# A graph layer pair on one core: eleven of 800 gather chunks per layer moved from GpSimd's indirect transfers to single-row transfers issued by SyncE

## The chip, the cores and the metric

The kernel runs on one core of a Trainium2 chip. The metric is device time in microseconds (us) of one execution, median of the runs shown. The core has five sequencers that matter here: TensorE (PE), VectorE (DVE), ScalarE (ACT), GpSimd (POOL) and SyncE (SP, which only issues DMAs and waits). Sixteen DMA engines serve all of them.

## The reference, cut to what matters

```python
h = relu(layernorm(x))                      # x is 6250 x 512, float32
x = x + segment_sum((h @ W0)[src] * edge_weight[:, None], dst, 6250)      # 106250 edges, sorted by dst
h = relu(layernorm(x))
support = h @ W1
agg = segment_sum(support[src] * edge_weight[:, None], dst, 6250)
x = x + (relu(agg + b) + h)
```

Among the 106250 edges are 6250 self-loops (node to itself), which the kernel computes apart.

## The kernel before, in words

The sum over the edges is taken before the product with the weights, since both are linear. In a first stage (about 109 us) the kernel computes h for the first layer and writes it to DRAM as `h_dram[0]`: one row of 2 KB per node, 512 float16 values and 512 float16 remainders. In the same stage it builds tables of the edges: `idxT` holds, for each of 800 chunks (columns) of 128 edges, the source node of each edge.

Then each of two layers (`for l in range(2)`) goes through 50 blocks of 16 chunks. A block is four groups (`q`) of four chunks (`c`).

- **POOL** gathers. For each chunk it issues one `indirect_dma_start` (L586), which fetches 128 rows of `h_dram[l]` by the node numbers in `idx_now` (a block's 16 columns of `idxT`, copied by DVE) into one of the 16 slots of `rows`. A slot is free again once the same group of the block before has been summed (the wait on `s_sum` ahead of each group).
- **PE** sums. `add_up(bl, q)` (L868) waits for each chunk's rows (`s_rows`) and multiplies the placed edge weights with them, two matmuls of 128x512 float16 per chunk, and increments `s_sum` after each group. `fold_up` (L886) then turns the sum of the group before, and DVE adds it into `aggT` (L1325). `project` (L843) multiplies a finished tile of 128 nodes with the layer's weights. In the first layer `loops_first` (L896, raises `s_la`) and `loops_second` (L905) add the self-loops.
- **DVE** and **ACT** place the weights, copy the sums out of PSUM, and finish each tile: residual, and in the first layer the norm and h for the second layer.
- **SP** moves the tiles, in program order. In the first layer, per tile (`one_tile`): wait for the finished tile, store h (L385) and y (L390); wait for `s_la`, load the x rows of a later tile for its self-loops (`xl`, L380); wait for the y store, and load the x rows of the tile after next (`xt`, L376). The `xl` rows are wanted by ACT in the middle of the next block, as are the `xt` rows by DVE. In the second layer it is one store of the output (L395) and one load of y (L376) per tile. There is one tile per block, and the tile stored lags the blocks by two to three.

`with pool.If(flag == 1)` and its like on the other engines select this path for inputs whose edges are spread evenly over the nodes; the other path, by single chunks, is for any input.

The lines that set the order are these, and SP's are in `one_tile`:

```python
for q in range(GB):                                    # POOL, L580 on
    pool.wait_ge(s_sum, START + g + 1 - GB)
    for c in range(GC):
        pool.indirect_dma_start(out=rows[:, k, :], ...)
```

Of the kernel before, what the change touches and what calls it, by code (L numbers as in the profile page):

```python
# [23 lines left out]
def gnn_kernel(nc, x, src, dst, edge_weight, w_first, w_second, bias, out):  # L24
# [5 lines left out]
    P = 128  # L30
# [33 lines left out]
    WHOLE = E // P  # L64
    GEN = WHOLE + 1
    TABLES, SPLIT = 2, 16
    assert ROUNDS * XB == STEPS and ROUNDS == 6 and STEPS * LN == TILES - 1
# [13 lines left out]
    with ctx:  # L81
        def sb(name, shape, dt):
            return ctx.enter_context(nc.sbuf_tensor(name, shape, dt))
# [4 lines left out]

        h_dram = [nc.dram_tensor(f"h{l}_dram", (N, 2 * D), f16, kind="Internal").ap() for l in range(2)]
        y_dram = nc.dram_tensor("y_dram", (N, D), f32, kind="Internal").ap()  # L90
        sum_dram = nc.dram_tensor("sum_dram", (N + P, D), f32, kind="Internal").ap()
# [5 lines left out]
        relT = sb("relT", [P, CHUNKS + AHEAD * GC], f32)  # L97
        w3 = sb("w3", [P, CHUNKS + AHEAD * GC, 3], bf16)
        idx_now = sb("idx_now", [P, 2, BLOCK], i32)
        wmat = sb("wmat", [P, 2, KD, D], f32)  # L100
# [159 lines left out]
        s_aggr_go = sem("vector_may_aggregate")  # L260
        s_idx = sem("indices_staged")
        s_rows = [sem(f"rows_gathered{k}") for k in range(BLOCK)]
        s_places = sem("places_copied")
# [64 lines left out]
        def _(sp):  # L328
# [79 lines left out]

            def layer(l, loops_out):
                load(l, 0, 0)  # L410
# [4 lines left out]
                if loops_out:  # L415
# [35 lines left out]
            with sp.If(flag == 1):  # L451
                for l in range(2):
                    layer(l, l == 0)
            with sp.Else():
# [5 lines left out]
        def _(pool):  # L460
# [112 lines left out]
            with pool.If(flag == 1):  # L573
                for l in range(2):
                    h_ready(l)
                    with pool.Fori(0, BLOCKS // 2) as i:
                        for m in range(2):
                            bl = 2 * i + m
                            pool.wait_ge(s_idx, l * BLOCKS + bl + 1)
                            for q in range(GB):  # L580
                                g = l * GROUPS + bl * GB + q
                                pool.wait_ge(s_sum, START + g + 1 - GB)
                                before_indexed()
                                for c in range(GC):
                                    k = q * GC + c
                                    pool.indirect_dma_start(  # L586
                                        out=rows[:, k, :], out_offset=None, in_=h_dram[l][:, :],
                                        in_offset=bass.IndirectOffsetOnAxis(ap=idx_now[:, m, k:k + 1], axis=0),
                                    ).then_inc(s_rows[k], 16)
            with pool.Else():  # L590
                for l in range(2):
# [226 lines left out]
        def _(pe):  # L818
# [40 lines left out]
            with pe.If(flag == 1):  # L859
                for l in range(2):  # L860
                    def add_up(bl, q):
                        g = l * GROUPS + bl * GB + q
                        pe.wait_ge(s_hot3, START + g + 1)
                        pe.wait_ge(s_evac, START + g - 1)
                        for c in range(GC):
                            pe.wait_ge(s_rows[q * GC + c], 16 * (l * BLOCKS + bl + 1))
                            for part_ in range(2):
                                last = nc.tensor.matmul(  # L868
                                    ps[:, q % 2, :], hot3[:, q, c, :],
                                    rows[:, q * GC + c, part_ * D:(part_ + 1) * D],  # L870
                                    start=(c == 0 and part_ == 0), stop=(c == GC - 1 and part_ == 1))
# [44 lines left out]

                    def body(i, last=False, begin=False):
                        for m in range(2):
# [6 lines left out]
                            for q in range(GB):  # L925
                                if ends and q == 2:
                                    project_at_once(TILES - 2, GROUPS - GB + 1)
                                add_up(bl, q)
                                if (q or m) and not (ends and q == 3):
# [13 lines left out]
                    for i in range(LAG):  # L943
                        body(i, begin=i == 0)
                    with pe.Fori(LAG, BLOCKS // 2 - 1) as i:
                        body(i)
                    body(BLOCKS // 2 - 1, last=True)

# [511 lines left out]
```

## Time and profile before

| | |
|---|---|
| median of 3 runs | 2161.17 us (2160.83 to 2164.91) |
| profiled execution | 2157.44 us |
| its span, first to last instruction | 2155.8 us |
| PE, POOL, DVE, ACT busy | 1766.2, 1597.1, 1015.8, 522.1 us |
| granted TensorE clock, mean | 0.890 |
| mean busy share of 16 DMA engines in the first layer, in the second | 0.83, 0.78 |

The profiled execution lies 1.6 us outside its span. The share of busy time is an average over the whole span. A span on POOL in this profile is the building of one indirect transfer, not the transfer: that is done by the DMA engines. Matmuls are pipelined, so that a busy PE is not a PE at its peak. DMA issues of SP stand as SPq, and take time on SP's sequencer; the transfer itself lands later.

### The profile page before, as it was taken

How to read it: one execution, taken by the hardware profiler on the slowest of the kernel's cores; microseconds unless marked ns; L12 is line 12 of the kernel's file. 1: busy time of each engine (PE TensorE's matmuls, PEld its weight loads, DVE VectorE, ACT ScalarE, POOL GpSimd, SP SyncE). 2: the span in 40 equal slices, each digit the busy share in tenths (PEclk: the TensorE clock that was granted, in tenths of full speed). 3: DMA queues.
4: the chain of work that ended last, by engine and by line, in shares of the span. 5: the costliest groups of instructions: out<-in, count | busy, mean ns of one | idle time of the engine just before them, and what ended most of it. 6: DMA issues, size and time to landing. Idle time of an engine off the chain costs nothing.

```text
span 2155.8 us, 32113 instructions
## 1 busy us (share of the span) xinstructions
PE 1766.2 (82%) x8238; PEld 1021.1 (47%) x8238; DVE 1015.8 (47%) x3261; ACT 522.1 (24%) x850; POOL 1597.1 (74%) x1683
## 2 busy tenths in 40 slices
PE   0168899899899899889886888878888888888887
PEld 0034555555555555555553444444444444544444
DVE  8765656555555555555552333333333233333333
ACT  5624222232233232323221111111111111111111
POOL 7777777777777777777756777777777777777775
PEclk9999989899899899999997888888898898888989
DMA  7688888888888888888866777777777777777775
GB/s 267 232 257 246 259 258 268 259 265 260 260 265 256 261 262 261 262 259 260 264 201 198 230 239 230 240 239 229 239 239 239 230 240 238 230 239 239 231 239 172
DMA packets 188082, 525.94 MB, mean 244 GB/s; under 512 B 32107, under 2 KB 34501, under 8 KB 188053
## 3 DMA queue, kind: packets, MB, share of 16 engines
q0 software_dynamic: 128000, 419.53, 64.9%
q1 hardware_dynamic: 60053, 106.08, 13.9%
q8 instruction: 12, 0.20, 0.0%
q14 instruction: 17, 0.14, 0.0%
HBM read 474.26 MB, written 51.20 MB: 244 GB/s over the span
## 4 chain that ended last, share of the span: by engine, by line
POOL 31%; PE 24%; issue 22%; DMA 14%; DVE 5%; ACT 1%; DVEq 1%; POOLq 0%; SPq 0%; ACTq 0%
POOL rows L586 31%; DMA rows<-h_dram,idx_now 14%; PE ps L868 11%; PE ps L843 6%; PE ps L886 6%; DVE stats L1000 1%; PE ps L905 1%; ACT wmat L650 1%; DVE scratch L1248 0%; DVE aggT L1325 0%; PE ps L896 0%; DVEq L1345 0%; DVE rows L1126 0%; ACT scratch L650 0%; DVE scratch L1018 0%
## 5 line engine op out<-in xcount | busy, mean ns | idle before, releaser
L586 POOL DMA_INDIRECT rows<-h_dram,idx_now x1600 | 1518.4, 949 | 514.1 <-issue 478.2
L868 PE MATMUL ps<-rows,scratch 128*128 128x512 f16 x3200 | 930.6, 427 | 257.3 <-DMA rows<-h_dram,idx_now 253.8
L868 PEld LDWEIGHTS ps<-rows,scratch 128*128 128x128 bf16 x3200 | 311.8, 110 | 764.8 <-DMA rows<-h_dram,idx_now 414.2
L761 ACT ACTIVATE scratch<-ps 128x512 f32<-128x512 f32 x400 | 237.7, 595 | 1183.8 <-PE ps L868 1182.7
L886 PEld LDWEIGHTS ps<-fold,scratch 128*128 128x128 f32 x3200 | 476.7, 217 | 85.5 <-issue 24.5
L1248 DVE SCALAR_TENSOR_TENSOR scratch<-ps,relT,w 128x126 bf16<-128x126 f32 x1612 | 448.5, 341 | 81.8 <-issue 43.6
L886 PE MATMUL ps<-fold,scratch 128*128 128x42 f32 x3200 | 455.8, 298 | 18.8 <-DVE aggT L1325 16.4
L1325 DVE TENSOR_TENSOR aggT<-aggT,ps 128x168 f32 x400 | 131.1, 328 | 591.6 <-PE ps L886 591.3
L843 PE MATMUL ps<-wmat,scratch 128*128 128x512 f32 x752 | 362.0, 626 | 0.0
L843 PEld LDWEIGHTS ps<-wmat,scratch 128*128 128x128 f32 x752 | 142.2, 200 | 144.7 <-issue 144.7
L1226 DVE TENSOR_TENSOR ps<-ps,scratch 128x512 f32<-128x512 f32 x49 | 34.3, 699 | 164.1 <-PE ps L843 164.1
L1201 DVE TENSOR_TENSOR ps<-scratch,ps 128x512 f32<-128x512 f32 x49 | 34.1, 696 | 136.3 <-PE ps L843 136.3
L699 ACT ACTIVATE scratch<-aggT 128x512 f32 (+1 forms) x94 | 59.2, 630 | 116.0 <-DVE aggT L1325 116.0
L905 PE MATMUL ps<-diag_b,scratch 128*128 128x128 f32 (+1 forms) x392 | 78.4, 363 | 6.4 <-DVE diag_b L1301 5.6
L905 PEld LDWEIGHTS ps<-diag_b,scratch 128*128 128x128 f32 (+1 forms) x392 | 68.6, 263 | 7.5 <-DVE diag_b L1301 7.5
L726 ACT ACTIVATE std<-mv,eps 128x1 f32<-128x1 f32 x49 | 14.4, 295 | 230.2 <-DVE mv L1206 230.2
L1295 DVE TENSOR_SCALAR place<-ps,tile_node 128x128 bf16<-128x128 f32 x245 | 67.8, 344 | 0.0
L823 PE MATMUL ps<-ident,rows 128*128 128x128 f32 x21 | 5.2, 427 | 74.1 <-DVE rows L1126 62.0
L1307 DVE TENSOR_REDUCE loop_w<-ps 128x3 f32 (+1 forms) x49 | 7.9, 161 | 108.2 <-PE ps L886 108.2
L896 PE MATMUL ps<-diag_a,xl 128*128 128x128 f32 (+1 forms) x392 | 55.7, 285 | 0.0
L737 ACT ACTIVATE scratch<-ps,shift,rstd 128x512 f32<-128x512 f32 x49 | 38.1, 777 | 50.3 <-DVE shift L1211 50.3
L896 PEld LDWEIGHTS ps<-diag_a,xl 128*128 128x128 f32 (+1 forms) x392 | 47.7, 192 | 0.0
(115 smaller groups left out, 700.1 us busy)
## 6 DMA issues: line engine op xcount, KB each, us to landing
rows<-h_dram,idx_now POOLq DMA_INDIRECT x1600, 3.8
scratch<-in_x_dram SPq DMA_DIRECT2D x24, 512.0 KB, 4.3
h_dram<-scratch SPq DMA_DIRECT2D x24, 512.0 KB, 3.0
scratch<-in_x_dram SPq DMA_DIRECT2D x48, 256.0 KB, 5.1
xl<-in_x_dram SPq DMA_DIRECT2D x48, 256.0 KB
h_dram<-scratch SPq DMA_DIRECT2D x48, 256.0 KB
y_dram<-scratch SPq DMA_DIRECT2D x48, 256.0 KB
scratch<-y_dram SPq DMA_DIRECT2D x48, 256.0 KB, 4.8
```

The lines of the kernel that those rows point to most:

```text
L586: pool.indirect_dma_start(out=rows[:, k, :], out_offset=None, in_=h_dram[l][:, :], in_offset=bass.IndirectOffsetOnAxis(ap=idx_now[:, m, k: ...
L699: act.activation(stage[:, b], aggT[:, :, bass.ds(t * P, P)], ACT.Copy).then_inc(s_stage, 1)
L737: act.activation(ht[:, b, :], ps[:, bank, :], ACT.Relu, bias=shift[:, b, 0:1], scale=rstd[:, b, 0:1])
L761: act.activation(agg[:, q % 2, :], ps[:, q % 2, :], ACT.Copy).then_inc(s_evac, 1)
L843: last = nc.tensor.matmul(ps[:, 6 + b, :], sums(k), wmat[:, l, k, :], start=(k == 0), stop=(k == KD - 1))
L868: last = nc.tensor.matmul(ps[:, q % 2, :], hot3[:, q, c, :], rows[:, q * GC + c, part_ * D:(part_ + 1) * D], start=(c == 0 and part_ == 0) ...
L886: last = nc.tensor.matmul(ps[:, 4, k * WIN:(k + 1) * WIN], agg[:, q % 2, k * P:(k + 1) * P], fold[:, :], start=True, stop=True)
L896: last = nc.tensor.matmul(loop_sum[:, k * P:(k + 1) * P], xl[0:n, k * P:(k + 1) * P], diag_a[0:n, :], start=True, stop=True)
L905: last = nc.tensor.matmul(loop_next[:, k * P:(k + 1) * P], ht[0:n, b, k * P:(k + 1) * P], diag_b[0:n, :], start=True, stop=True)
L1248: last = nc.vector.scalar_tensor_tensor(out=hot3[:, q, k, 0:3 * WIN].rearrange("p (a j) -> p a j", a=3), in0=places, scalar=relT[:, bass.d ...
L1295: last = nc.vector.tensor_scalar(place[:, j, :], offsets[:, DROP - 1 - j:DROP - 1 - j + P], tile_node[:, bass.ds(u, 1)], None, ALU.is_equal)
L1325: nc.vector.tensor_tensor(cols, cols, ps[:, 4, 0:KD * WIN].rearrange("p (k j) -> p k j", k=KD), ALU.add).then_inc(s_add, 1)
```

## The change

Of each layer's 800 chunks, eleven are gathered by SP: the last chunk (slot 15) of every fourth block, blocks 7, 11, ... 47. They go to a buffer of their own, `rows_own`, one DMA per row, 128 per chunk. SP reads the node numbers four at a time from `own_idx` in SBUF into its registers, and uses each as the row's address. The 128 rows of a chunk are issued in seven batches (20, 16, 20, 16, 20, 16, 20 rows) between SP's stores and loads of four tiles. The first batch waits until the block that used the buffer before (four blocks earlier) has been summed. At the start of the first layer SP writes the eleven columns of node numbers to `own_dram` once; at each fourth tile it loads one of its rows into `own_idx`. POOL skips the eleven chunks; PE waits for `s_own` in their place. The loops of POOL and PE now take four blocks per turn, and SP's takes four tiles.

```diff
+    QUADS = (BLOCKS - 2) // 4 - 1
+    BATCHES = (20, 16, 20, 16, 20, 16, 20)
...
+            def own_rows(l, j, batch):
+
+                if batch == 0:
+                    sp.wait_ge(s_own_idx, 16 * (l * QUADS + j + 1))
+                    sp.sem_inc(s_own_go, 1)
+                    sp.wait_ge(s_sum, START + l * GROUPS + 4 * GB * (j + 1))
+                    sp.sem_inc(s_own_go, 1)
+                at = sum(BATCHES[:batch])
+                for p0 in range(at, at + BATCHES[batch], 4):
+                    nodes = nc.values_load_multi_w_load_instructions(
+                        own_idx[0:1, p0:p0 + 4], engines=(mybir.EngineType.SP,), min_val=0, max_val=N - 1,
+                        skip_runtime_bounds_check_because="src names nodes of the graph")[1]
+                    for e, node in enumerate(nodes):
+                        p = p0 + e
+                        sp.dma_start(rows_own[p:p + 1, :].rearrange("p (s a) -> p s a", s=4),
+                                     h_dram[l][bass.ds(node, 1), :].rearrange("p (s a) -> p s a", s=4)
+                                     ).then_inc(s_own[l], 16)
+
-            def one_tile(l, j, b, u=None):
+            def one_tile(l, j, b, u=None, quad=None, k=0):
                 if l == 0:
                     store_h(2 * j + b, b)
                     store_y(2 * j + b, b)
+                    if quad is not None and k:
+                        own_rows(l, quad, 2 * k - 1)
                     if u is not None:
                         sp.wait_ge(s_la, START + u)
                         load_for_loops(u)
...
                 load(l, 2 * j + b + 2, b)
-
-            def layer(l, loops_out):
+                if quad is not None:
+                    if l == 1 and k:
+                        own_rows(l, quad, 2 * k - 1)
+                    own_rows(l, quad, 2 * k)
...
-                with sp.Fori(0, PAIRS - 2) as j:
-                    for b in range(2):
-                        one_tile(l, j, b, 2 * j + b + OWN if loops_out else None)
+                if own:
+                    if l == 0:
+                        sp.wait_ge(s_idxT, 1)
+                        first = 8 * BLOCK - 1
+                        sp.dma_start(own_dram.rearrange("k p -> p k"),
+                                     idxT[:, first:first + 4 * BLOCK * (QUADS - 1) + 1:4 * BLOCK],
+                                     allow_slow_non_contiguous=True).then_inc(s_own_table, 16)
+                        sp.wait_ge(s_own_table, 16)
+                    with sp.Fori(0, QUADS) as quad:
+                        sp.dma_start(own_idx[:, :], own_dram[bass.ds(quad, 1), :]).then_inc(s_own_idx, 16)
+                        for k in range(4):
+                            one_tile(l, 2 * quad + k // 2, k % 2, 4 * quad + k + OWN if loops_out else None, quad, k)
...
+                                    if own and m and k == BLOCK - 1:
+                                        continue
                                     pool.indirect_dma_start(
...
-                            pe.wait_ge(s_rows[q * GC + c], 16 * (l * BLOCKS + bl + 1))
+                            k = q * GC + c
+                            if k < BLOCK - 1:
+                                pe.wait_ge(s_rows[k], 16 * (l * BLOCKS + bl + 1))
+                            elif own:
+                                pe.wait_ge(s_own[l], 16 * P * quad)
...
+                                    rows_own[:, half] if own and k == BLOCK - 1 else rows[:, k, half],
```

SP's order in the loop of the first layer, before: a tile's two stores, and its two loads. L385 stores h, L390 stores y, L380 loads `xl`, L376 loads `xt`; ISA rows are register operations and waits.

```order
L385 ISA
L385 DMA h_dram<-scratch 128x1024
L388 REGISTER_ALU
L390 ISA
L390 DMA y_dram<-scratch 128x512
L402 REGISTER_ALU
L380 ISA
L380 DMA xl<-in_x_dram 128x512
L404 ISA
L376 ISA
L376 DMA scratch<-in_x_dram 128x512
```

The same place of the changed program, from the load of `xt` of a quad's first tile (L386 there) on: the waits ahead of the first batch, and its first four rows and the next register load. One register load with its four rows stands 32 times in a turn of four tiles.

```order
L386 DMA scratch<-in_x_dram 128x512
L410 ISA
L412 REGISTER_ALU
L416 TENSOR_LOAD own_idx
L421 ISA
L421 DMA rows_own<-h_dram 1x1024
L421 ISA
L421 DMA rows_own<-h_dram 1x1024
L421 ISA
L421 DMA rows_own<-h_dram 1x1024
L421 ISA
L421 DMA rows_own<-h_dram 1x1024
```

Behind the 20 rows of the first batch comes the next tile's store, which before stood right behind the load: each store and each load of SP now has 16 or 20 row transfers ahead of it.

POOL's order at the end of a block, before (four groups of four gathers):

```order
L586 DMA rows<-h_dram,idx_now 128x1024 x4
L582 REGISTER_ALU
L586 DMA rows<-h_dram,idx_now 128x1024 x4
L576 REGISTER_ALU
L576 COMPARE_AND_BRANCH
```

and in the changed program at the end of every fourth block (L636 is the gather there):

```order
L636 DMA rows<-h_dram,idx_now 128x1024 x4
L630 REGISTER_ALU
L636 DMA rows<-h_dram,idx_now 128x1024 x3
L643 REGISTER_ALU
L643 COMPARE_AND_BRANCH
```

The last group has three gathers in place of four, so that four blocks are 63 gathers in place of 64.

## Rows read from the trace of the kernel before

**Rows 1.** The page: busy time, and the costliest groups with the idle time before them.

```profile
PE 1766.2 (82%) x8238; PEld 1021.1 (47%) x8238; DVE 1015.8 (47%) x3261; ACT 522.1 (24%) x850; POOL 1597.1 (74%) x1683
...
L586 POOL DMA_INDIRECT rows<-h_dram,idx_now x1600 | 1518.4, 949 | 514.1 <-issue 478.2
L868 PE MATMUL ps<-rows,scratch 128*128 128x512 f16 x3200 | 930.6, 427 | 257.3 <-DMA rows<-h_dram,idx_now 253.8
```

**Rows 2.** Timeline of POOL: start, length, operation, and idle time before it.

```profile
1003.46 0.94 POOL L586 DMA_INDIRECT rows<-h_dram,idx_now  x1 [0.30 <-issue]
1004.71 0.94 POOL L586 DMA_INDIRECT rows<-h_dram,idx_now  x1 [0.30 <-issue]
```

**Rows 3.** Busy time by stretch (a layer's inner part each); last columns clock, DMA share, GB/s.

```profile
200.00:1060.00 860.00, 776.09 (x3963) 475.61 (x3964) 480.28 (x1577) 248.20 (x426) 651.40 (x686) 0.91 0.83 261
1200.00:2080.00 880.00, 745.15 (x3171) 409.50 (x3170) 311.16 (x1012) 132.79 (x220) 665.65 (x705) 0.86 0.78 236
```

**Rows 4.** Timeline of SP in the second layer: one tile's store and load.

```profile
1604.84 0.35 SPq L395 DMA_DIRECT2D out_dram<-scratch  x1
1605.39 0.34 SPq L376 DMA_DIRECT2D scratch<-y_dram  x1
```

**Rows 5.** Single lines of SP: ns min/median/max, first and last start.

```profile
L354 SPq DMA_DIRECT2D rows<-in_dst_dram x1: 240/240/240, 4.4 to 4.4; - x1
...
L354 SPq DMA_DIRECT2D rows<-in_edge_weight_dram x1: 251/251/251, 10.8 to 10.8; - x1
...
L362 SPq DMA_DIRECT2D scratch<-in_x_dram x1: 273/273/273, 90.8 to 90.8; - x1
...
L380 SPq DMA_DIRECT2D xl<-in_x_dram x50: 334/355/526, 112.3 to 1104.4; - x50
...
L376 SPq FUSED_REGOPS  x66: 55/55/60, 197.7 to 2066.4; - x66
...
L376 SPq MOVE scratch<-in_x_dram x44: 29/29/29, 197.8 to 1063.5; - x44
```

**Rows 6.** Loads of registers from SBUF: DVE's of four values, SP's of one.

```profile
L1345 DVEq TENSOR_LOAD <-base_i x100: 340/345/1161, 123.7 to 2123.1; - x100
...
L450 SPq TENSOR_LOAD <-flag_i x1: 482/482/482, 108.9 to 108.9; - x1
```

**Rows 7.** Timeline of SP in the first layer: two tiles.

```profile
601.92 0.35 SPq L380 DMA_DIRECT2D xl<-in_x_dram  x1
602.58 0.35 SPq L376 DMA_DIRECT2D scratch<-in_x_dram  x1
609.50 0.35 SPq L385 DMA_DIRECT2D h_dram<-scratch  x1
610.11 0.35 SPq L390 DMA_DIRECT2D y_dram<-scratch  x1
619.08 0.35 SPq L380 DMA_DIRECT2D xl<-in_x_dram  x1
619.53 0.38 SPq L376 DMA_DIRECT2D scratch<-in_x_dram  x1
```

**Rows 8.** Timeline at the end of a block of the first layer, PE and SP.

```profile
1000.50 1.89 PE L868 MATMUL ps<-rows,scratch 128*128 128x512 f16 x8
...
1003.03 1.14 PE L896 MATMUL ps<-diag_a,xl 128*128 128x128 f32 x8
...
1004.36 0.35 SPq L380 DMA_DIRECT2D xl<-in_x_dram  x1
...
1005.01 0.35 SPq L376 DMA_DIRECT2D scratch<-in_x_dram  x1
```

**Rows 9.** Time from issue to landing, of line L376 and of line L586.

```profile
DMA to landing us min/median/max: 2.6/5.0/12.2
...
DMA to landing us min/median/max: 3.4/3.8/7.9
```

**Rows 10.** DMA queues: packets, MB, share of 16 engines' span.

```profile
q0 software_dynamic: 128000, 419.53, 64.9%
q1 hardware_dynamic: 60053, 106.08, 13.9%
```

More of the change, by code:

```diff
@@ L65, in gnn_kernel @@
     GEN = WHOLE + 1
+    QUADS = (BLOCKS - 2) // 4 - 1
+    BATCHES = (20, 16, 20, 16, 20, 16, 20)
+    assert sum(BATCHES) == P and BLOCKS == 4 * (QUADS + 1) + 2 and 2 * QUADS == (TILES - 1) // 2 - 2
     TABLES, SPLIT = 2, 16
@@ L98, in gnn_kernel @@
         w3 = sb("w3", [P, CHUNKS + AHEAD * GC, 3], bf16)
+        rows_own = sb("rows_own", [P, 2 * D], f16)
+        own_idx = sb("own_idx", [1, P], i32)
         idx_now = sb("idx_now", [P, 2, BLOCK], i32)
@@ L261, in gnn_kernel @@
         s_idx = sem("indices_staged")
+        s_own = [sem(f"own_rows_gathered{l}") for l in range(2)]
+        s_own_table = sem("own_index_table_written")
+        s_own_go = sem("own_rows_begun")
+        s_own_idx = sem("own_indices_loaded")
         s_rows = [sem(f"rows_gathered{k}") for k in range(BLOCK)]
@@ L407, in one_tile, with layer @@
                 load(l, 2 * j + b + 2, b)
-            def layer(l, loops_out):
+                if quad is not None:
+                    if l == 1 and k:
+                        own_rows(l, quad, 2 * k - 1)
+                    own_rows(l, quad, 2 * k)
+            def layer(l, own):
+                loops_out = own and l == 0
                 load(l, 0, 0)
@@ L422, in layer @@
                         load_for_loops(u)
-                with sp.Fori(0, PAIRS - 2) as j:
-                    for b in range(2):
-                        one_tile(l, j, b, 2 * j + b + OWN if loops_out else None)
+                if own:
[10 more added lines that the diff above has]
+                            one_tile(l, 2 * quad + k // 2, k % 2, 4 * quad + k + OWN if loops_out else None, quad, k)
+                else:
+                    with sp.Fori(0, PAIRS - 2) as j:
+                        for b in range(2):
+                            one_tile(l, j, b)
                 for b in range(2):
@@ L452, in _ @@
                 for l in range(2):
-                    layer(l, l == 0)
+                    layer(l, True)
             with sp.Else():
@@ L575, in _, with blocks @@
                     h_ready(l)
-                    with pool.Fori(0, BLOCKS // 2) as i:
+                    def blocks(i, own=False):
                         for m in range(2):
@@ L589, in _ @@
                                     ).then_inc(s_rows[k], 16)
+                    for i in range(2):
+                        blocks(i)
+                    with pool.Fori(1, QUADS + 1) as j:
+                        blocks(2 * j)
+                        blocks(2 * j + 1, own=True)
+                    blocks(BLOCKS // 2 - 1)
             with pool.Else():
@@ L860, in _, with add_up @@
                 for l in range(2):
-                    def add_up(bl, q):
+                    def add_up(bl, q, turn, quad, own):
                         g = l * GROUPS + bl * GB + q
@@ L865, in add_up @@
                         for c in range(GC):
-                            pe.wait_ge(s_rows[q * GC + c], 16 * (l * BLOCKS + bl + 1))
+                            k = q * GC + c
[3 more added lines that the diff above has]
+                                pe.wait_ge(s_own[l], 16 * P * quad)
+                            else:
+                                gathered = bl + 1 if quad is None else 3 * quad + turn + 2
+                                pe.wait_ge(s_rows[k], 16 * (l * (BLOCKS - QUADS) + gathered))
                             for part_ in range(2):
+                                half = slice(part_ * D, (part_ + 1) * D)
                                 last = nc.tensor.matmul(
                                     ps[:, q % 2, :], hot3[:, q, c, :],
-                                    rows[:, q * GC + c, part_ * D:(part_ + 1) * D],
+                                    rows_own[:, half] if own and k == BLOCK - 1 else rows[:, k, half],
                                     start=(c == 0 and part_ == 0), stop=(c == GC - 1 and part_ == 1))
@@ L915, in project_at_once, with body @@
                         product(l, t % 2, lambda k: aggT[:, k, t * P:(t + 1) * P])
-                    def body(i, last=False, begin=False):
+                    def body(i, last=False, begin=False, quad=None, own=False):
                         for m in range(2):
@@ L927, in body @@
                                     project_at_once(TILES - 2, GROUPS - GB + 1)
-                                add_up(bl, q)
+                                add_up(bl, q, 2 * own + m, quad, own and m)
                                 if (q or m) and not (ends and q == 3):
@@ L944, in _ @@
                         body(i, begin=i == 0)
-                    with pe.Fori(LAG, BLOCKS // 2 - 1) as i:
-                        body(i)
-                    body(BLOCKS // 2 - 1, last=True)
+                    with pe.Fori(1, QUADS + 1) as quad:
+                        body(2 * quad, quad=quad)
+                        body(2 * quad + 1, quad=quad, own=True)
+                    body(BLOCKS // 2 - 1, last=True, quad=QUADS + 1)
                     project_at_once(TILES - 1, GROUPS)
```

1 line of the change is left out of this document (added).

## The prediction, written before the changed kernel ran

> **What bounds the kernel now.** I read the page first [rows 1]. PE is busiest, but it has 257 us of idle time ahead of its sums, nearly all of it for gathered rows, while POOL's gathers have idle time that waits for nothing ("issue"). POOL's timeline [rows 2] says what this is: a gather takes 0.94 us, 0.30 us of issue follow, and the next begins, one every 1.25 us, with no wait for a buffer between. So POOL sets the pace. The view by stretch [rows 3] confirms it for both layers: 860 us / 686 gathers = 1.254 us in the first, 880 / 705 = 1.248 us in the second. Four blocks, 64 gathers, last 80.2 us and 79.9 us. PE is busy 0.90 of the time in the first layer and 0.85 in the second, so it could follow a faster POOL. Since one gather in 64 goes, the change can give little; all depends on whether SP can issue 128 row transfers within four blocks. Four blocks with their own chunk are called a quad here.
>
> **What is removed.** 22 gathers of 1.25 us on POOL: 27.5 us, if nothing else gets in the way. That is the whole of the possible gain, 13.7 us per layer.
>
> **What is added, per row.** SP issues for each row one fused register operation, one move and one DMA. In the second layer SP does exactly this between a store and a load [rows 4]: from 1604.84 to 1605.39 is 0.55 us, of which 0.35 are the DMA and 0.20 all else (the 55 ns and 29 ns of rows 5, with the gaps). The DMA itself has no like: it moves one contiguous run. The nearest rows are L354, one run of 464 bytes, 0.24 and 0.25 us [rows 5]; a load of 106 rows took 0.27, one of 128 rows from a register's address 0.355 at the median [rows 5]. The first are the nearest in shape but ran at the very start, and have no register in them. I take 0.25 us; the ends are 0.20 (an estimate: 0.24 less a sixth, since a repeated operation can be quicker than a first one; the register loads of rows 6 differ by more, 0.482 and 0.345) and 0.355. A row is then 0.45 us (0.40 to 0.555), 128 rows 57.6 us (51 to 71).
>
> **Register loads.** 32 per quad, four values each. DVE's load of four values is 0.345 us at the median, SP's only one 0.482 [rows 6]. I take 0.345 and a gap of 0.04: 12.3 us (12.3 to 16.7). All rows of a quad: 69.9 us of SP's time. The Trainium skill, "DMA: Bandwidth & Descriptors", section "Latency and other measured facts", gives a floor of about 600 ns for such a load; this case's trace speaks against it for DVE (345 ns). By the page the loads would be 20.5 us, 8.2 more per quad, and the change slower by some 170 us instead of what follows.
>
> **Where SP's time lies, first layer.** SP has long waits there, but only inside a quad. The chain of a quad runs from the end of a block's sum (the buffer is free) to the sum of its own chunk four blocks later, which frees it again:
> - From the last matmul of the block (1000.50 + 1.89 = 1002.39) PE folds and does the self-loops, SP loads `xl` and `xt` until 1005.36 [rows 8]; the first batch starts behind them: 3.1 us.
> - The rows and their loads: 69.9 us.
> - Stores and loads of three tiles in between. Two stores are 609.50 to 610.46, two loads 601.92 to 602.93 [rows 7], each pair with 0.15 us of register work ahead: 2.3 us per tile, 6.9 us. Their own waits are over by then, since SP comes later than it did.
> - The last row lands: 2.6 us, the shortest of the tile loads [rows 9].
> - Two matmuls, 0.5 us (eight are 1.89, rows 8).
>
> Sum 83.0 us. POOL would need 63 x 1.254 = 79.0, and the quad took 80.2 before. So SP takes POOL's place as the bound: +2.8 us per quad, 11 quads, +31 us. Nothing can be worked off ahead, because the first batch may not start before the buffer is free. SP also gets late with its loads by 36 rows and a tile's 2.3 us per block of 20.7: 22.0 us, so about 1.3 us per block, on top of 2 us from the first. Usually 8 us or more lie between a load's issue at the block's end and its use in the middle of the next, against a landing of 5.0 us [rows 9], so this costs ACT and PE a little, and not on the chain. Behind the last quad POOL is a block ahead, and PE can take the last two blocks at its own pace: 0.10 idle of 40 us, about 3 us back after what it must still wait. First layer: +28 us.
>
> **Second layer.** No self-loops: the first batch starts 0.3 us behind the sum. Three tiles cost a store and a load, 1.0 us each [rows 4]. 0.3 + 69.9 + 3.1 + 2.6 + 0.5 = 76.4 us, less than POOL's 63 x 1.248 = 78.6. So SP is hidden, with 2.2 us to spare, and the gain comes in full: -1.25 x 11 = -14 us.
>
> **At nothing.** The write of the eleven columns and the wait for it stand ahead of the first tile, when SP waits tens of us anyway; without this cover it would cost some 5 us, once. The load of `own_idx` has a tile's wait ahead of its use. The gathers' bytes stay the same. PE does the same matmuls.
>
> **Sum.** +28 - 14 = +14 us against the profiled execution's 2157.4: 2171.4. That execution was 3.7 us under the median of the runs, so against those I predict **2175 us**.
>
> **Rivals.**
> 1. **SP is hidden in both layers** (faster). Decides at the price of a row: with its share of a register load I have 0.546 us; at 0.515 us the first layer's chain is 79.0 and POOL is the bound again. Then -27 us, 2134; in between the gain grows by 14 us for each 0.01 us per row, and change and no change meet at 0.536. For it: the DMA of one run may be well under 0.25 when repeated, and landing may be quicker for 2 KB than for 256 KB. Against: 0.24 is the lowest that any DMA row shows, and by it alone, all else as above, the sum is still only 0. Chance 0.35.
> 2. **A row costs as much as a tile's DMA** (0.355 us, or the register load 0.482 or more). With half of the way, 0.50 us per row, quads are 89.4 and 82.8 us: +9.2 x 11 + 2.9 x 11 = +133 us; at the full end SP needs 87.7 us for rows and loads, 20.6 and 14.3 us more per quad, +384 us. For it: only 128-row DMAs were issued with addresses from registers, all 0.33 to 0.36. Chance 0.15.
> 3. **One DMA engine becomes the bound.** The rows are one run each; if all of them go through one of the 16 engines, it gets 128 packets per quad more. Packets take on average 13.9% x 16 x 2155.8 / 60053 = 0.08 us on q1 and 0.175 us on q0 [rows 10]: 10 to 22 us. In the first layer it is busy 0.83 of 80.2 us [rows 3], 66.6; less one gather's share, 1 us, it would need 76 to 88 us. In the second it is 62.3 - 1 + 10 to 22, 71 to 83. With 14 us, 80 and 75: no gain in the first layer and 14 us in the second, so -14 us if SP alone would allow more; at the far end 88 and 83, +120 us. The Trainium skill, "DMA: Bandwidth & Descriptors", section "Why a DMA increments its semaphore by 16 and not by 1", says that a DMA that SP issues runs on k engines, k being the largest number up to 16 that divides the outer sizes of both sides, and that these are the lowest-numbered ones; no row here shows which engines carry a row. Chance 0.10.
>
> That the change does not do what it says is excluded by the order of its instructions; and the path with the 1600 gathers is the one taken.
>
> **How the numbers follow.** The forecast, SP as the bound of the first layer alone and within about -5 to +45 us of no change, gets 0.40; rivals 0.35, 0.15 and 0.10. About 0.2%, 4.3 us, is what a measurement of this kernel can tell from no change. Faster: rival 1's 0.35, 0.02 of the forecast, 0.03 of rival 3: 0.40. Same: 0.08, mostly the lower edge of the forecast. Slower: 0.52. The range reaches down to the full gain (2133) and up into rival 2 (2275), with the far ends of rivals 2 and 3 left out. The forecast's own range is 2156 to 2206.
>
> **What would show it.** In the changed profile: SP's DMAs of `rows_own` at a steady distance, 0.45 us within four and 0.83 across a load; quads of 83 us in the first layer and 78.6 in the second, by POOL's gathers per stretch; in the first layer PE waiting once per four blocks for `rows_own`, and POOL waiting for PE; SP's stores and loads late within a quad. Wrong it would be if POOL goes on at 1.25 us through the first layer's quads (rival 1), if PE waits for `rows_own` in both layers (rival 2), or if SP's rows are issued early enough and yet gathers land later than the 3.8 us of before (rival 3).

## The result, and the profile after

| | before | changed |
|---|---|---|
| median of 3 runs | 2161.17 us | 2318.37 us (2315.86 to 2319.28) |
| profiled execution | 2157.44 us | 2319.28 us |
| span | 2155.8 us | 2317.8 us |
| PE, POOL busy | 1766.2, 1597.1 us | 1758.4, 1577.1 us |
| granted clock, mean | 0.890 | 0.858 |

The changed kernel takes 1.0714 times as long (95% interval 1.0696 to 1.0731). The prediction had slower as the likeliest side, but with +14 us, 2175 us; it is +162 us by the two profiled executions and +157 by the medians, outside the range of 2133 to 2275 us.

The page of the changed kernel, groups of its part 5, beside [rows 1]:

```profile
L636 POOL DMA_INDIRECT rows<-h_dram,idx_now x1578 | 1498.4, 950 | 697.6 <-issue 470.3
L934 PE MATMUL ps<-rows,scratch 128*128 128x512 f16 x3156 | 889.3, 424 | 142.4 <-DMA rows<-h_dram,idx_now 137.0
L934 PE MATMUL ps<-rows_own,scratch 128*128 128x512 f16 x44 | 22.3, 609 | 250.2 <-DMA rows_own<-h_dram 250.2
L1268 DVE TENSOR_TENSOR ps<-scratch,ps 128x512 f32<-128x512 f32 x49 | 34.1, 696 | 285.9 <-DMA scratch<-in_x_dram 236.0
L771 ACT ACTIVATE xl<-xl,shift,rstd 128x512 f32<-128x512 f32 (+1 forms) x49 | 39.8, 812 | 223.4 <-DMA xl<-in_x_dram 223.4
```

A gather on POOL is as long as before, but its idle time is 698 us in place of 514. PE's wait for `rows_own` is 250 us, at 21 of the 22 chunks. New are also the waits of DVE and ACT for SP's late loads of `xt` (236 us) and `xl` (223 us).

Busy time by stretch, columns as in [rows 3]:

```profile
200.00:1060.00 860.00, 685.82 (x3547) 429.86 (x3546) 426.07 (x1410) 224.80 (x381) 568.52 (x598) 0.87 0.74 231
1350.00:2230.00 880.00, 704.30 (x3042) 391.18 (x3041) 300.54 (x976) 127.34 (x211) 630.29 (x667) 0.85 0.76 227
```

598 gathers in 860 us where there were 686, and 667 in 880 where there were 705: 63 gathers, a quad, take 90.6 us in the first layer and 83.1 in the second. From first register load to first register load, in SP's own trace, quads last 91.3 and 84.3 us on average; the stretches do not hold whole numbers of quads. Before, four blocks took 80.2 and 79.9 us, so the change is slower in both layers. The DMA engines are less busy than before (0.74 and 0.76), not more.

SP's timeline through one quad of the first layer:

```profile
659.69 0.23 SPq L467 DMA_DIRECT2D own_idx<-own_dram  x1
660.25 0.39 SPq L395 DMA_DIRECT2D h_dram<-scratch  x1
660.91 0.37 SPq L400 DMA_DIRECT2D y_dram<-scratch  x1
662.69 0.35 SPq L390 DMA_DIRECT2D xl<-in_x_dram  x1
665.00 0.35 SPq L386 DMA_DIRECT2D scratch<-in_x_dram  x1
666.36 10.66 SPq L421 DMA_DIRECT2D rows_own<-h_dram  x20
677.23 0.39 SPq L395 DMA_DIRECT2D h_dram<-scratch  x1
677.87 0.37 SPq L400 DMA_DIRECT2D y_dram<-scratch  x1
679.32 8.81 SPq L421 DMA_DIRECT2D rows_own<-h_dram  x16
...
737.54 10.59 SPq L421 DMA_DIRECT2D rows_own<-h_dram  x20
750.84 0.24 SPq L467 DMA_DIRECT2D own_idx<-own_dram  x1
```

From 659.69 to 750.84 is a quad, 91.2 us. The spans of L421 take in the register loads between the rows. From 666.36 to 748.13 SP issues rows, register loads or tile transfers and never waits. Single lines of SP give the prices (ns, min/median/max):

```profile
L421 SPq FUSED_REGOPS  x2816: 37/37/43, 209.0 to 2269.6; - x188
L421 SPq MOVE rows_own<-h_dram x2816: 29/29/37, 209.1 to 2269.7; - x188
L421 SPq DMA_DIRECT2D rows_own<-h_dram x2816: 224/228/720, 209.2 to 2269.7; - x188
...
L416 SPq TENSOR_LOAD <-own_idx x704: 465/564/1292, 208.5 to 2267.7; - x176
```

The row's DMA is 0.228 us at the median, under the 0.25 that I took; the register load is 0.564 (mean 0.598), not 0.345. The chain of waits (start, length, what it is), pieces of the same quad:

```profile
657.13 2.40 issue
660.91 3.91 DMA y_dram<-scratch
667.96 0.56 SPq L416
...
678.28 0.88 SPq L416
```

Two pieces stand there that my sum did not have. Behind the last row of a quad SP issues nothing for 2.4 us, right behind the branch with which it goes back to the start of its loop; and the store of y that then comes has to land, 3.9 us, before the next `xt` load and the first batch. The landing of the last row and PE's sum are not in this chain: PE has its own rows at 749.23, 7.7 us before the next first register load at 756.94. In the second layer the same place reads, in the chain of waits:

```profile
1426.99 3.26 issue
1430.41 2.60 DMA own_idx<-own_dram
1433.26 0.47 SPq L416
```

3.3 us of issue, and the landing of the new node numbers.

### The profile page after: what moved, and what is told of

Its sections match the earlier page's. It is cut to its first block, busy times and chain, and to the rows that moved or that the text cites. A ratio compares the mean times of both kernels' runs of the same rounds, so it can differ in the third digit from the quotient of the medians.

```text
span 2317.8 us, 41305 instructions
## 1 busy us (share of the span) xinstructions
PE 1758.4 (76%) x8238; PEld 1036.0 (45%) x8238; DVE 1012.7 (44%) x3261; ACT 525.3 (23%) x850; POOL 1577.1 (68%) x1661
## 3 DMA queue, kind: packets, MB, share of 16 engines
q1 hardware_dynamic: 67153, 111.87, 13.9%
## 4 chain that ended last, share of the span: by engine, by line
SPq 61%; issue 23%; PE 6%; DMA 3%; DVE 3%; POOL 2%; ACT 1%; DVEq 0%; POOLq 0%
SPq L421 37%; SPq L416 18%; PE ps L934 3%; POOL rows L636 2%; DMA y_dram<-scratch 2%; SPq L386 2%; PE ps L952 2%; DMA rows<-h_dram,idx_now 1%; PE ps L900 1%; SPq L395 1%; SPq L405 1%; DVE stats L1067 1%; SPq L390 1%; SPq L400 1%; ACT wmat L707 1%
## 5 line engine op out<-in xcount | busy, mean ns | idle before, releaser
L636 POOL DMA_INDIRECT rows<-h_dram,idx_now x1578 | 1498.4, 950 | 697.6 <-issue 470.3
L934 PE MATMUL ps<-rows,scratch 128*128 128x512 f16 x3156 | 889.3, 424 | 142.4 <-DMA rows<-h_dram,idx_now 137.0
L934 PEld LDWEIGHTS ps<-rows,scratch 128*128 128x128 bf16 x3156 | 323.8, 112 | 614.9 <-DMA rows<-h_dram,idx_now 224.6
L952 PE MATMUL ps<-fold,scratch 128*128 128x42 f32 x3200 | 466.4, 302 | 32.6 <-DVE aggT L1392 30.5
L934 PE MATMUL ps<-rows_own,scratch 128*128 128x512 f16 x44 | 22.3, 609 | 250.2 <-DMA rows_own<-h_dram 250.2
L934 PEld LDWEIGHTS ps<-rows_own,scratch 128*128 128x128 bf16 x44 | 3.0, 110 | 260.8 <-DMA rows_own<-h_dram 260.5
L771 ACT ACTIVATE xl<-xl,shift,rstd 128x512 f32<-128x512 f32 (+1 forms) x49 | 39.8, 812 | 223.4 <-DMA xl<-in_x_dram 223.4
L962 PE MATMUL ps<-diag_a,xl 128*128 128x128 f32 (+1 forms) x392 | 70.6, 336 | 21.4 <-ACT xl L771 21.4
L962 PEld LDWEIGHTS ps<-diag_a,xl 128*128 128x128 f32 (+1 forms) x392 | 61.0, 237 | 22.6 <-issue 22.6
L971 PE MATMUL ps<-diag_b,scratch 128*128 128x128 f32 (+1 forms) x392 | 59.4, 298 | 6.4 <-DVE diag_b L1368 5.6
L971 PEld LDWEIGHTS ps<-diag_b,scratch 128*128 128x128 f32 (+1 forms) x392 | 51.1, 203 | 7.5 <-DVE diag_b L1368 7.5
```

Of the source, the lines that this page charges most:

```text
L636: pool.indirect_dma_start(out=rows[:, k, :], out_offset=None, in_=h_dram[l][:, :], in_offset=bass.IndirectOffsetOnAxis(ap=idx_now[:, m, k: ...
L934: last = nc.tensor.matmul(ps[:, q % 2, :], hot3[:, q, c, :], rows_own[:, half] if own and k == BLOCK - 1 else rows[:, k, half], start=(c = ...
L952: last = nc.tensor.matmul(ps[:, 4, k * WIN:(k + 1) * WIN], agg[:, q % 2, k * P:(k + 1) * P], fold[:, :], start=True, stop=True)
L962: last = nc.tensor.matmul(loop_sum[:, k * P:(k + 1) * P], xl[0:n, k * P:(k + 1) * P], diag_a[0:n, :], start=True, stop=True)
L971: last = nc.tensor.matmul(loop_next[:, k * P:(k + 1) * P], ht[0:n, b, k * P:(k + 1) * P], diag_b[0:n, :], start=True, stop=True)
```

## The experiments

My theory after the result: SP's issue time is the bound in both layers, by the register loads above all, and the stretch between two quads comes on top. Rivals: the small transfers slow the DMA engines; or the gain on POOL was never there. Each ratio below is to the kernel before as measured beside that run, with medians of 2163.11 to 2168.03 us, so a difference of a few us between two experiments can come from that alone.

**e1_left_out: nobody gathers the eleven chunks.**

```diff
             def own_rows(l, j, batch):
+                return
...
                             elif own:
-                                pe.wait_ge(s_own[l], 16 * P * quad)
+                                pass
...
-                                    rows_own[:, half] if own and k == BLOCK - 1 else rows[:, k, half],
+                                    rows[:, k, half],
```

> POOL leaves the 22 chunks out as in the change, and nobody gathers them: no register loads, no row transfers, no table of node numbers; PE sums the rows that slot 15 still holds from the block before, so 22 of 1600 chunks are summed with wrong rows. Theory (POOL's pace of 1.25 us was the bound, and SP's issue time is what took the gain away): 22 x 1.25 = 27 us less than before, 2134 us. Rival (the gain was never there, because PE, or the longer loops of POOL and PE, take POOL's place): 2155 us or more.

Measured: 2134.58 us, 0.9858 of before (0.9842 to 0.9875). By stretch:

```profile
200.00:1060.00 860.00, 773.27 (x4073) 474.09 (x4073) 494.33 (x1623) 255.63 (x439) 650.63 (x685) 0.94 0.83 263
1200.00:2080.00 880.00, 748.94 (x3204) 411.99 (x3204) 312.65 (x1018) 134.68 (x223) 665.52 (x705) 0.86 0.78 236
```

POOL's pace is unchanged, 685 and 705 gathers, so the 22 gathers left out are the time saved. The gain was there: 31 us, 27 to 34 by the interval, against 27.5 expected of 22 gathers. (The one write of the table of node numbers, which the expectation has as left out, is still in this run.)

**e2_one_load: all rows, but one register load per chunk.**

```diff
+                    if p0 == 0:
-                    nodes = nc.values_load_multi_w_load_instructions(
+                        held[:] = nc.values_load_multi_w_load_instructions(
...
+                    nodes = held
```

> All 128 row transfers of a chunk stay, each from a register's address, but the registers are loaded once per chunk and the same four rows are fetched 32 times (wrong rows in 22 chunks). 31 loads of 0.598 + 0.03 us go per quad, 19.5 us. Theory (SP's issue time is the bound): the quads of 91.2 and 85.2 us would need only 71.7 and 65.7 us of SP, POOL sets the pace again, and the time is that of the run without any gather by SP, some 2134 to 2140 us. Rival (2816 small transfers slow the DMA engines, or one of them): the transfers are all there, so most of the loss stays, over 2250 us.

Measured: 2135.74 us, 0.9865 (0.9849 to 0.9882), the time of e1_left_out within 1.2 us. 

```profile
200.00:1060.00 860.00, 771.89 (x4073) 473.91 (x4073) 494.27 (x1623) 255.51 (x439) 650.94 (x684) 0.94 0.84 266
```

All 2816 row transfers are there, and cost nothing that can be measured. They repeat four addresses per chunk, which could favour the memory; e11_filled below, with the right rows, has POOL at its full pace too. That rules out my rival 3, and leaves SP's time. It does not say which of SP's instructions: with the same four registers the rows' address computations went as well, from 2816 to 88.

```profile
L425 SPq FUSED_REGOPS  x88: 37/37/43, 209.2 to 2005.1; - x88
```

Two starts within four rows are 0.338 us apart here and 0.435 in the changed kernel, so that the edit took some 12 us per chunk off SP besides the 19.5 us of loads.

**e3_load16: eight loads of 16 values in place of 32 of four.**

```diff
-    BATCHES = (20, 16, 20, 16, 20, 16, 20)
+    BATCHES = (16, 16, 16, 16, 32, 16, 16)
...
-                        own_idx[0:1, p0:p0 + 4], engines=(mybir.EngineType.SP,), min_val=0, max_val=N - 1,
+                        own_idx[0:1, p0:p0 + 16], engines=(mybir.EngineType.SP,), min_val=0, max_val=N - 1,
```

> Eight loads of 16 values per chunk in place of 32 of four, batches of 16, 16, 16, 16, 32, 16, 16 rows; the right rows. If a load costs by the instruction (0.56 us whatever it brings): 24 x 0.6 = 14.4 us less per quad, 76.8 and 70.8 us, POOL is the bound, about 2134 to 2145 us. If it costs by the value (0.14 us each): 16 values are 2.3 us, nothing changes, 2318 us. In between, a floor of 0.2 us and 0.1 us per value: 8 x 1.8 in place of 32 x 0.6, 5 us less per quad, about 2215 us.

Measured: 2191.69 us, 1.0116 (1.0099 to 1.0133). The load's row, and a stretch of the first layer:

```profile
L416 SPq TENSOR_LOAD <-own_idx x176: 1141/1240/2860, 207.7 to 2119.1; - x176
```

```profile
660.00:1100.00 440.00, 379.79 (x1949) 235.33 (x1947) 235.11 (x776) 124.02 (x210) 315.98 (x331) 0.89 0.80 250
```

16 values are 1.24 us against 0.56 for four: neither by the instruction alone nor by the value alone. The two medians make 0.34 us and 0.056 per value, an estimate. It took 127 us off. A quad of the first layer is 440 / 331 x 63 = 83.7 us, still over POOL's 79.0, and over the 76.8 of my case "by the instruction". None of my three cases was met; the one in between, 2215 us, was nearest. The mean load was 1.51 us, because behind a store of y it took 2.3: eight are 12.0 us per chunk in place of 32 x 0.598 = 19.1, 7.1 us less per quad.

**e4_bunched: the loads of a batch first, then its rows.**

```diff
+                of = {}
                 for p0 in range(at, at + BATCHES[batch], 4):
-                    nodes = nc.values_load_multi_w_load_instructions(
+                    of[p0] = nc.values_load_multi_w_load_instructions(
...
-                    for e, node in enumerate(nodes):
+                for p0 in range(at, at + BATCHES[batch], 4):
+                    for e, node in enumerate(of[p0]):
```

> The same loads and rows as the change, but all loads of a batch (four or five) ahead of all its rows. If a load is slow on SP because it waits for the DMA issued just before it (0.92 us behind a tile's store, 0.56 behind a row, 0.345 on DVE, which issues none), only the first of a batch does: 25 x 0.22 = 5.5 us less per quad, about 2200 us. If SP's load simply takes 0.56 us: 2318 us as the change.

Measured: 2210.51 us, 1.0202 (1.0185 to 1.0219).

```profile
L417 SPq TENSOR_LOAD <-own_idx x704: 292/296/1323, 208.0 to 2141.8; - x176
```

This is 108 us less than the changed kernel, near the 2200 of the theory. The same 704 loads of four values are 0.296 us at the median when most stand behind another load, and 0.564 when most stand behind a row's DMA. In the changed kernel's trace, by what SP issued just before: 0.564 behind a row (583 loads), 0.92 behind a store of y (33; the piece at 678.28 above is one), 0.88 behind the second layer's load of y, which follows a store (44), and 0.49 behind the first layer's load of `xt` (44). So the place of a load decides its price on SP: a DMA issue ahead of it makes it dearer than another load does, and not every DMA by the same.

**e5_unrolled: SP's eleven turns written out.**

```diff
-                    with sp.Fori(0, QUADS) as quad:
+                    for quad in range(QUADS):
```

> The change with SP's eleven turns of a layer written out one behind the other, no branch back; nothing else differs. In the changed profile 2.4 us (first layer) and 3.3 us (second) of issue stand in the chain where SP goes back to the start of its loop of four tiles, and the queues of instructions carry 1.29 MB where they carried 0.34. If that is the fetch of the loop's start at every turn: 11 x (2.4 + 3.3) = 63 us less, about 2255 us. If SP fetches straight code no faster, or the time is that of something else: 2318 us or more.

Measured: 2252.77 us, 1.0415 (1.0396 to 1.0434).

```profile
200.00:1060.00 860.00, 723.32 (x3712) 444.14 (x3711) 448.16 (x1480) 235.87 (x400) 592.25 (x625) 0.89 0.77 242
1350.00:2150.00 800.00, 651.07 (x2861) 361.23 (x2861) 281.98 (x915) 120.13 (x200) 589.98 (x624) 0.87 0.77 234
```

66 us less, near the 63 expected, but not by the turn alone. The 2.4 and 3.3 us behind the branch are gone: in the second layer, for one, the load of the next node numbers starts at 1385.87, 0.05 us behind the last row. But SP then waits for something else, in the first layer for the chain that I had predicted, here at the end of another quad:

```profile
902.03 1.34 DMA rows_own<-h_dram
903.42 1.04 PE ps L934 x2
904.46 1.56 PE ps L952 x8
906.02 1.86 PE ps L962 x8
```

So the stretch between two quads fell only by 1.9 us in each layer (8.8 to 6.9, and 5.6 to 3.7). The rest of the gain lies inside the quads, 1.9 us in the first layer and 1.0 in the second: with the turns written out, the addresses of the tile transfers are constants, and the register operations ahead of them are gone (32 fewer instructions in a quad of the first layer). My "nothing else differs" was wrong there. That the idle time behind the branch is the fetch of instructions is inferred: the queues of instructions carried 1.29 MB in the changed kernel, 0.34 before and 1.02 here, where the code is longer.

**e6_idx_once: and the node numbers loaded once.**

```diff
-        own_idx = sb("own_idx", [1, P], i32)
+        own_idx = sb("own_idx", [QUADS, P], i32)
...
+                        sp.dma_start(own_idx[:, :], own_dram[:, :]).then_inc(s_own_idx, 16)
-                        sp.dma_start(own_idx[:, :], own_dram[bass.ds(quad, 1), :]).then_inc(s_own_idx, 16)
...
-                        own_idx[0:1, p0:p0 + 4], engines=(mybir.EngineType.SP,), min_val=0, max_val=N - 1,
+                        own_idx[j:j + 1, p0:p0 + 4], engines=(mybir.EngineType.SP,), min_val=0, max_val=N - 1,
```

> As e5_unrolled, and the node numbers of all eleven chunks are loaded into SBUF once, on eleven partitions, in place of a load of 128 numbers per quad that the first batch waits for. In the second layer that wait (issue at 1430.41, first register load at 1433.26) is in the chain: 2.8 us less per quad of the second layer, and 0.6 us of issue less in the first: 37 us less than e5_unrolled. If the wait is covered by the tile's store and load: 10 us less at most.

Measured: 2253.41 us, 1.0414 (1.0397 to 1.0431), no change against e5_unrolled. I had read the 2.6 us of the chain above as removable. Once the turn of the loop is gone, the last row's landing and PE's sum take as long, and the first batch waits for them instead. SP's waits (total us, times, longest) in e5_unrolled, and then here:

```profile
SPq L413 <- PE ps L934: 24.2, 10, 18.1
SPq L411 <- DMA own_idx<-own_dram: 16.9, 10, 2.2
```

```profile
SPq L413 <- PE ps L934: 39.2, 11, 17.8
```

16.9 us of waiting for the node numbers went, and 15.0 us of waiting for PE's sum came. Removing a piece of a chain gains only what the wait next to it leaves.

**e7_all16: e6_idx_once with loads of 16 values** (the diffs of e3_load16 and e6_idx_once together).

> Both of these and register loads of 16 values. From e3_load16 (quads of 84.2 us in the first layer and 78.8 in the second): 3.0 us less for the turn and the index load in the first, so 81.2 against 80.2 before, and the second layer hidden at 78.6. First layer +11 us, second -14 us, about 2160 us: equal to before within 0.5%. If SP's lateness within a quad has a price of its own, 2175 us.

Measured: 2163.55 us, 0.9997 (0.9984 to 1.001): equal to before, as expected. By stretch, first layer:

```profile
200.00:1060.00 860.00, 764.82 (x3982) 478.77 (x3981) 480.17 (x1584) 251.40 (x428) 636.18 (x667) 0.90 0.82 259
```

667 gathers are 81.2 us per quad, over POOL's 79.0, while the second layer has 705 as before: it is hidden, the first is not. SP's timeline at the start of a quad of the first layer:

```profile
762.48 6.49 SPq L421 DMA_DIRECT2D rows_own<-h_dram  x16
769.02 0.38 SPq L395 DMA_DIRECT2D h_dram<-scratch  x1
769.45 0.42 SPq L400 DMA_DIRECT2D y_dram<-scratch  x1
775.30 0.35 SPq L390 DMA_DIRECT2D xl<-in_x_dram  x1
775.69 0.43 SPq L386 DMA_DIRECT2D scratch<-in_x_dram  x1
777.62 6.49 SPq L421 DMA_DIRECT2D rows_own<-h_dram  x16
```

**e8_reordered: the first batch ahead of the wait for the y store.**

```diff
                         load_for_loops(u)
+                    if quad is not None and k == 0:
+                        own_rows(l, quad, 0)
                     sp.wait_ge(s_yst[b], 16 * (j + 1))
```

> As e7_all16, and in the first layer the first batch of a quad is issued ahead of SP's wait for the y store, so that the 3.9 us in which that store lands run beside the rows. Takes up to 2.3 us out of the chain of a quad (a load of xl ends at 754.23, the next load starts at 756.22): 81.2 - 2.3 = 78.9, POOL sets the pace in both layers: about 2140 us, faster than before and close to the 2134 of the run without SP's gather. If the load of xt, now behind 16 rows, comes too late for VectorE, the gain is lost again: 2160 us or more.

Measured: 2168.18 us, 1.0012 (0.9999 to 1.0025). My expectation (2140 us) failed, and the timeline above shows why: in e7_all16 SP waits at 769.87 for the self-loop product (`xl` at 775.30), by which time y has landed; the next load follows at once. I had taken the wait from the changed kernel, where y is stored later. The wait to go round was the one before it, for the self-loop product.

**e9_split_first, e10_whole_first: the first batch ahead of that wait too.**

```diff
+                    if quad is not None and k == 0:
+                        own_rows(l, quad, 0, 0)
                     if u is not None:
                         sp.wait_ge(s_la, START + u)
                         load_for_loops(u)
+                    if quad is not None and k == 0:
+                        own_rows(l, quad, 0, 1)
                     sp.wait_ge(s_yst[b], 16 * (j + 1))
```

> As e7_all16; in the first layer the first batch's load and 8 of its 16 rows are issued as soon as the buffer is free, ahead of SP's wait for the self-loop product, and 8 between the load of xl and the wait for the y store. In e7_all16 the chain of a first-layer quad is 73.4 us from the first load to the last row, 2.4 to PE's matmul, 5.4 from there to the next first load: 81.2. Theory (the stretch behind the sum, in which SP waits for the fold, the product and the y store before it may begin, is what keeps the first layer over POOL's 79.0): 5.4 becomes 1.2 and 73.4 becomes 74.6 with the load of xl in it, 78.2, POOL sets the pace in both layers, 2163.6 - 2.2 x 11 = 2139 us or less, faster than before by 1.2%. Rival (loads of xl and xt, now later by 4.8 and 6 us, hold up ACT and DVE and with them PE): 2160 to 2180 us, with waits of ACT for xl and of DVE for xt as in the changed kernel (223 and 236 us there).

In e10_whole_first all 16 rows stand at the first of the two places.

> As e9_split_first with all 16 rows of the first batch ahead of both loads, which come 8 us later than in e7_all16. Same chain for SP (78.2 us), so by the theory alone 2139 us as well; if the lateness of the tile loads has a price, this is slower than e9_split_first, by up to 3 us per quad of the first layer (8 us late less the 5 us of slack): up to 2172 us.

Measured: 2157.42 us, 0.9946 (0.9931 to 0.9961), and 2158.38 us, 0.9959 (0.9944 to 0.9974). Both are a little faster than before, by under half of what the theory wanted (1.2%), and the lateness of the loads shows no price between them that the intervals could tell. First-layer quads are 80.7 and 80.3 us where 78.2 was expected. What may have taken the rest stands in the timeline of e9_split_first:

```profile
618.37 0.36 SPq L386 DMA_DIRECT2D scratch<-in_x_dram  x1
621.97 0.37 SPq L395 DMA_DIRECT2D h_dram<-scratch  x1
```

SP is now early, and idle for 3.2 us for the next finished tile. The next run tests this.

**e11_filled: 16 rows into that gap.**

```diff
-    BATCHES = (16, 16, 16, 16, 32, 16, 16)
+    BATCHES = (32, 16, 16, 16, 16, 16, 16)
...
-                    if k or l == 1:
-                        own_rows(l, quad, 2 * k)
+                    own_rows(l, quad, 2 * k, 2 if l == 0 and k == 0 else None)
```

(Piece 2 of a first batch is its second half of 16 rows.)

> As e9_split_first with 16 more rows right behind the first xt load of a first-layer quad, taken from the batch of 32 in the middle. In e9_split_first SP stands idle there from 618.73 to 621.97 for the next finished tile, so that its quads are 80.8 us though its own work is 77.1 - 3.2 us. Theory (SP's issue time within the quad is all that is left over POOL's 79.0): 80.8 - 3.2 = 77.6, POOL sets the pace in both layers, 1.8 x 11 = 20 us less than e9_split_first, about 2137 us and near the 2134 of the run with no gather by SP. Rival (tile stores and loads that come later hold up the others): no faster than e9_split_first, 2157 us.

Measured: 2139.55 us (2133.33 to 2141.96), 0.9884 (0.9868 to 0.9901).

```profile
200.00:1060.00 860.00, 775.18 (x4079) 470.74 (x4079) 491.44 (x1623) 256.85 (x440) 650.35 (x685) 0.94 0.84 265
1200.00:2080.00 880.00, 743.15 (x3216) 392.51 (x3214) 315.25 (x1023) 134.67 (x224) 665.62 (x704) 0.90 0.79 240
```

POOL has its full pace in both layers, and this with all rows right. The kernel is 1.2% faster than before; leaving the chunks out gave 1.4%.

## Why the prediction was wrong

The step that failed is the price of SP's register load. I put 32 loads of 0.345 us and a gap into the sum; they took 0.598 us each. With that one term right, my own sum gives 91.1 us per quad in the first layer and 84.5 in the second; measured are 91.3 and 84.3. So SP, which I had hidden in the second layer, was the bound in both. That the sum comes out so closely is in part luck, as two more errors below cancel.

- **The bound before: right.** POOL's 1.25 us per gather. I said 27 us at most; e1_left_out gave 31, with 27 inside its interval.
- **A row: right.** I took 0.45 us; two starts within four rows are 0.435 us apart on average, from all rows of the trace. Over 128 rows I had 1.9 us too much.
- **The register load: the term that was mis-sized.** I took DVE's 0.345 us for SP's load, and gave as the upper end SP's own single one, 0.482. It is 0.598 on average: 32 x (0.598 - 0.345) = 8.1 us per quad. e3_load16 and e4_bunched, which change the loads and keep rows and transfers, took 127 and 108 us off. The Trainium skill's floor of about 600 ns ("DMA: Bandwidth & Descriptors", section "Latency and other measured facts") was near for the changed kernel (0.564 us at the median), and I had set it aside by a row of another engine whose load stands behind no DMA. Taken with my other terms it would have given +170 us; the measured change is +162. e4_bunched shows, though, that it is not a floor: 0.296 us behind another load.
- **The stretch between quads: wrong path.** I had 6.2 us from the last row to the next first load, by the row's landing, PE's sum, fold and self-loops, and the two loads. The timeline has 666.36 - 0.64 (the load ahead) + 91.2 - 748.13 = 8.8 us, and all of it is SP's own: 2.4 us behind the branch, the stores, and the landing of a y store that is itself late. Neither was in the sum. The path that I had predicted appears only in e5_unrolled, at 6.9 us. The missing 2.6 us and the 1.9 us too much for the rows nearly cancel.
- **The second layer: wrong by the same two.** I had 76.4 us, hidden behind 78.6. It is about 84 us: rows and loads with three tiles 78.8 us where I had 73.0, the rest turn and waits, 5.6 us where I had 3.4.
- **Added up.** 11 x (91.2 - 80.2) + 11 x (84 - 79.9) = 166 us; the measured 162 leaves 4 us given back outside the quads, about the 3 that I had.
- **Rival 2** is what came, at 0.15: SP as the bound of both layers. Not by the row's DMA, which it named first and which is 0.228 us, but by the register load "0.482 or more", which it named beside it; its price for half of the way was +133 us.
- **Rival 1** did not come. Its 2134 us is the time of e1_left_out, and within 6 us of e11_filled.
- **Rival 3: no.** Shown by e2_one_load and e11_filled. The packets fit one packet and one completion per row: q1 has 67153 packets in place of 60053, and 2 x 2816 for the rows, 1408 + 16 for the table of node numbers and its completions, and 2 x 22 for its loads are 7100. So each row may well have gone through a single engine, as this rival had it, but that cost nothing.

The signs that I had named were there: PE waiting once in four blocks for `rows_own`, POOL for PE, SP's tile transfers late. "PE waits for `rows_own` in both layers" was the one that told against the forecast.

## What to carry to other kernels

Work moved to an idle sequencer is priced by that sequencer, with the instructions in front of it: take a duration from the same engine and behind the same kind of instruction, or, where there is only one row at hand, give the term a wide range. Bunch register loads, or load more values at a time, rather than mixing them with DMA issues. When a chain is only just too long, look at its start and end (what must be over before it may begin, the turn of the loop, who is early and idle) before its body; here five edits of order and size (loads of 16 values, turns written out, node numbers loaded once, first batch split, the gap filled) turned +7.1% into -1.2%, though the third gained nothing by itself.

## What the runs showed of the hardware that I had not expected

- SP's register load of four values: 0.296 us behind another load, 0.49 behind the first layer's load of a tile, 0.564 behind a one-row DMA, 0.92 behind a store of y; 16 values 1.24 us at the median. What makes it wait there is not shown.
- Behind the branch back to the start of its loop, SP issues nothing for 2.4 us in the first layer (485 instructions per turn in the trace) and 3.3 in the second (453).
- PE pays for its waits twice. By stretch, while it waits for the own rows and just behind (columns as in [rows 3]):

```profile
735.00:749.00 14.00, 0.00 (x0) 0.00 (x0) 2.69 (x7) 1.11 (x2) 5.41 (x6) 0.59 0.54 177
749.00:755.00 6.00, 5.77 (x26) 5.41 (x27) 0.76 (x4) 2.04 (x3) 3.01 (x4) 0.50 0.40 119
```

Behind 14 us without a matmul the granted clock is 0.50, the 1.2 GHz level, and the matmuls on `rows_own` are 0.609 us at the median against 0.379 for the others (L934, x3156). The fold is slower there too: eight matmuls are 1.77 us at 750.06, against 0.98 at 1429.71 in the second layer. In the first layer of the changed kernel this is not in SP's chain, which then has its turn and its stores; in e5_unrolled it is.
